# Expert numbers of four sorted blocks loaded by one register load, in place of one load a block

## The chip, the cores and the metric

One core of a Trainium2 chip runs the kernel. The metric is device time in microseconds of one execution, the median of several. Engines are named as in the profile: PE is the tensor engine (PEld its weight loads, PEldq or PEq its sequencer's own instructions), DVE the vector engine, ACT the scalar engine, POOL the GpSimd engine, SP the engine that issues most DMAs.

## The reference

The kernel computes one decoder layer on 64 sequences of 64 tokens of width 128: self-attention, cross-attention and a mixture of experts, each followed by a residual sum and a normalisation. The change lies in the last part. Each token goes through one shared expert and through the two of eight routed experts with the largest gates:

```python
gates = jax.nn.sigmoid(xf @ Wg)
vals, idx = jax.lax.top_k(gates, TOP_K)
vals = vals / vals.sum(axis=-1, keepdims=True)
w = jnp.zeros((T, E), x.dtype).at[jnp.arange(T)[:, None], idx].add(vals)
shared = jax.nn.silu(xf @ Ws1) * (xf @ Ws3) @ Ws2
h = jax.nn.silu(jnp.einsum('td,edf->tef', xf, We1)) * jnp.einsum('td,edf->tef', xf, We3)
routed = jnp.einsum('tef,efd,te->td', h, We2, w)
out = (shared + routed) / (N_SHARED + TOP_K)
```

Only the experts that a token has chosen are computed: tokens are sorted by expert first.

## The kernel before

The layer is written by hand, engine by engine, with semaphores. Self-attention and cross-attention take the first 470 us or so. The tokens are cut into two halves of 18 and 14 tiles of 256 rows' choices (SPLIT, L399). For each half, VectorE works out where each chosen token belongs when sorted by expert, and `block_experts` (L549) writes into one row of integers, `rt0_expert` or `rt1_expert`, which expert each sorted block of 128 rows belongs to. There are 43 blocks in the first half and 35 in the second (BLOCKS, L400), enough for any input. POOL scatters the rows to DRAM in sorted order (L561), SP loads them back in chunks of up to 8 blocks (CHUNKS, L401; L925), and writes each finished chunk's result back to DRAM (`keep`, L930), from where POOL gathers it token by token (L1710).

The expert stage is one loop over n on TensorE (L1235). Its 110 blocks are 10 shared ones (a tile of the tokens, through the shared expert), then the 78 routed ones, then 22 shared ones. Iteration n does, in this order: the three products of `up` for block n (L1159 to L1161), the load of the expert number for block n + 1 (`expert`, L1131), `drain`, which in the first iterations holds work left over from cross-attention and the sorting sums of the second half, the two products of `down` for block n - 2 (L1180, L1181), the transpose of the rows of block n + 2 (`rows_in`, L1148) and the transposes of the hidden values of block n - 1 (`turn_hidden`, L1170). Each engine takes its instructions in the order in which they are written.

Between them ScalarE copies the transposed rows (L1613), takes the SiLU (L1619) and copies the transposed hidden values (L1625), which `down` waits for through the semaphore ff_ht. VectorE takes the low parts of the rows (L1385), multiplies (L1392) and takes the result of `down`, into the sorted rows (L1398) or the sum of a shared block (L1403). `down` waits for VectorE's last take through the semaphore ff_y (L1176).

The weights of all nine experts lie in SBUF. A routed block's number is loaded into a register of TensorE's sequencer, checked to lie between 0 and 8, and the products' weight addresses are computed from it by register operations in front of L1159, L1160, L1180 and L1181. A shared block has the number 8 from the start, so it has neither a load nor register operations.

Of the kernel before, what the change touches and what calls it, by code (L numbers as in the profile page):

```python
# [33 lines left out]
E, FF = 8, 256  # L34
# [362 lines left out]

STEPS = PAIRS // 2
SPLIT = (18, 14)  # L399
BLOCKS = tuple((n * P * 2 + E * (P - 1)) // P for n in SPLIT)  # L400
CHUNKS = (((0, 7), (7, 15), (15, 23), (23, 31), (31, 39), (39, BLOCKS[0])), ((0, 8), (8, 16), (16, 24), (24, 32), (32, BLOCKS[1])))  # L401
COUNTED = 13
# [9 lines left out]
def routing_constants(sb):  # L412

    most, blocks = max(SPLIT), max(BLOCKS)
    r = {"gate": sb("rt_gate", [P, PAIRS, E]), "keep": sb("rt_keep", [P, most, E]), "ones": sb("rt_ones", [P, P]),
# [8 lines left out]
def routing_half(sb, sem, n, x, y):  # L424

    tiles, first = SPLIT[n], sum(SPLIT[:n])
    h = {"x": x, "y": y, "size": tiles, "tiles": slice(first, first + tiles), "blocks": BLOCKS[n]}
    h.update({k: sb(f"rt{n}_" + k, [P, tiles, E]) for k in ("sel", "pick")})
# [3 lines left out]
    h["ranks"] = sb(f"rt{n}_ranks", [P, 2 * E])  # L432
    h["expert"] = sb(f"rt{n}_expert", [P, BLOCKS[n]], I32)
    h.update({k: sem(f"rt{n}_" + k) for k in ("cleared", "sent", "gates", "l_exp", "r_sums", "ranked", "y_out")})
# [134 lines left out]
def prepare(nc, sem, const, sa, banks, raw, wu, bq_row, colsum, bv, bu, w_in, b_in, cuts, y_bias, stats, mean, var, rstd, power,  # L569
# [126 lines left out]
    def on_pool(pool):  # L696
# [33 lines left out]
        def between(i):  # L730
# [18 lines left out]
            if i == 27:  # L749
                pool.wait_ge(s["rt"], 9)  # L750
                nc.gpsimd.tensor_scalar(r["full"][:, :], r["block"][:, 0:max(SPLIT)], float(P), None, ALU.mult).then_inc(s["rt"], 1)

# [38 lines left out]
def expert_memory(sb):  # L791

    m = {"rows": [[sb(f"ff_rows{n}_{c}", [P, hi - lo, D]) for c, (lo, hi) in enumerate(CHUNKS[n]) if n or c] for n in range(2)]}
    m["back"] = [sb(f"ff_back{n}", [P, 2, SPLIT[n], D]) for n in range(2)]
    return m

def cross_and_experts(nc, sem, const, sa, pr, load_first, load_rest, m, fm, total, ps, ctx, cn, cn_in, act, mean, rstd, ident, wqk, wvu, bk, y_bias, power, eps, one, ff,
# [25 lines left out]

    ROUTED = sum(BLOCKS)
    N = ROUTED + PAIRS
    LAST = [range(0, FRONT), range(FRONT, 23), range(23, 29), range(29, 32)]
    first_total = m["first_total"]
    ROUTED_AT = [FRONT + BLOCKS[0] + 8 + (8 * t + 4) // 5 for t in range(SPLIT[0])]
    ROUTED_AT += [ROUTED + max(FRONT + 6 + (9 * u + 4) // 5, SPLIT[0] + 2 + u) for u in range(SPLIT[1])]  # L830
# [6 lines left out]
    def shared(n):  # L837
        if n < FRONT:
            return n
        return n - ROUTED if n >= FRONT + ROUTED else None  # L840
# [62 lines left out]
    def where(n):  # L903
        half, b = (0, n - FRONT) if n < FRONT + BLOCKS[0] else (1, n - FRONT - BLOCKS[0])
        c = [hi > b for _, hi in CHUNKS[half]].index(True)
        return half, c, b - CHUNKS[half][c][0], b

    def source(n):
        if shared(n) is not None:
            return act[:, shared(n), :]  # L910
        half, c, at, _ = where(n)
        return rows[half][c][:, at, :]

    with nc.Block() as block:
# [62 lines left out]
        def _(pe):  # L977
# [153 lines left out]
            def expert(n):  # L1131
                if shared(n) is not None:
                    return E
                half, _, _, b = where(n)
                if b == 0:
                    pe.wait_ge(halves[half]["gates"], SORTED)
                return pe.value_load(halves[half]["expert"][0:1, b:b + 1], min_val=0, max_val=E)

            def rows_in(n):
                if shared(n) is None:  # L1140
                    half, c, at, _ = where(n)
                    if at == 0:
                        pe.wait_ge(x_in[half][c], 16)
                if n == 0:
                    pe.wait_ge(s["v"], 4 * STEPS)
                else:
                    pe.wait_ge(f["lo"], n)
                nc.tensor.transpose(ps_x[:, 0:P], source(n), ident[:, :]).then_inc(f["xt_ps"], 1)  # L1148
# [82 lines left out]
            turn_prob(STEPS - 1, 0, late_bank, free_late)  # L1231
            pe.wait_ge(w2_in, 48)
            rows_in(1)
            e = {0: expert(0)}
            for n in range(N + 2):  # L1235
                if n < N:
                    up(n, e[n])
                if n + 1 < N:
                    e[n + 1] = expert(n + 1)
                drain(n)  # L1240
                if n >= 2:
                    down(n - 2, e[n - 2])
                if n + 2 < N:
                    rows_in(n + 2)
                if 1 <= n <= N:
                    turn_hidden(n - 1)
# [625 lines left out]
```

## Time and profile before

| what | value |
|---|---|
| time, median of 3 runs | 687.96 us (687.85 to 688.5) |
| the profiled execution's own time | 688.02 us |
| its span in the profile | 686.3 us |
| PE busy | 640.5 us, 93% of the span |
| DVE, ACT, POOL busy | 542.9, 414.7, 314.9 us |

The span runs from the first to the last instruction in the profile; the time adds what lies around it. The 1.7 us between them is taken to stay. Loads into registers, checks, register operations and waits of a sequencer are not counted as busy; a query for their line shows them. Matmul durations overlap, since matmuls are pipelined: the distance between two starts is what counts.

### The profile page before, as it was taken

The numbers are of one execution on the slowest core, as the hardware profiler recorded it, in microseconds if no ns is written. First come the engines' busy times: TensorE is split into PE (matmuls) and PEld (weight loads), VectorE is DVE, ScalarE is ACT, GpSimd is POOL, SyncE is SP. The second block draws the span as 40 slices with busy tenths as digits, with TensorE's granted clock in tenths as the row PEclk, the third lists the DMA queues.
The fourth block names the chain that finished last, engine by engine and source line by source line (L and its number), as shares of the span: only waits on it lengthen the run. The fifth ranks groups of instructions, "written<-read, shape, count | busy, mean of one in ns | idle before, by whom it ended". The sixth has DMA issues, their size and how long they took to land.

```text
span 686.3 us, 25727 instructions
## 1 busy us (share of the span) xinstructions
PE 640.5 (93%) x10344; PEld 545.1 (79%) x10344; DVE 542.9 (79%) x1406; ACT 414.7 (60%) x978; POOL 314.9 (46%) x320
## 2 busy tenths in 40 slices
PE   6999999999899999999999999998979999999990
PEld 3777777778799999999999988997857777777870
DVE  7899999974698877887797999876585555787887
ACT  3677776652666666666666665666556555565650
POOL 4457666534443224332222214777317601774671
PEclk9999999997999999999999999999999999999995
DMA  8222121000400000000000000111513362333133
GB/s 264 85 64 64 47 64 53 4 2 26 109 11 26 25 26 25 26 3 10 11 10 11 10 11 18 36 33 37 156 42 91 101 165 55 84 84 89 52 93 100
DMA packets 52066, 38.10 MB, mean 56 GB/s; under 512 B 3952, under 2 KB 48496, under 8 KB 51952
## 3 DMA queue, kind: packets, MB, share of 16 engines
q1 hardware_dynamic: 47856, 28.07, 14.3%
q0 software_dynamic: 4096, 8.40, 4.2%
q8 instruction: 86, 1.41, 0.9%
q14 instruction: 28, 0.23, 0.1%
HBM read 19.94 MB, written 16.52 MB: 53 GB/s over the span
## 4 chain that ended last, share of the span: by engine, by line
PE 80%; DVE 15%; ACT 2%; issue 2%; ACTq 0%; POOL 0%; DVEq 0%; POOLq 0%
PE banks L1180 5%; PE banks L1029 5%; PE banks L1002 5%; PE banks L170 5%; PE banks L1003 4%; PE banks L1004 4%; PE banks L226 4%; PE banks L1039 3%; PE banks L1161 3%; PE banks L1050 3%; PE banks L1159 3%; PE banks L147 3%; PE banks L1160 3%; PE banks L1181 3%; PE banks L1170 3%; DVE ca_top L1276 3%
## 5 line engine op out<-in xcount | busy, mean ns | idle before, releaser
L1686 POOL TENSOR_TENSOR ca_prob<-ca_prob,ca_rsum 128x1024 f32<-128x1024 f32 x32 | 60.9, 1904 | 162.8 <-DVE ca_rsum L1288 162.8
L322 POOL TENSOR_TENSOR sa_prob<-sa_logit,sa_top 128x512 f32<-128x512 f32 x64 | 65.4, 1043 | 57.2 <-DVE sa_top L270 54.2
L1710 POOL DMA_INDIRECT ff_back<-y_sorted,rt_pos x64 | 61.1, 954 | 63.0 <-DMA y_sorted<-ff_rows 44.1
L1392 DVE TENSOR_TENSOR ff_hidden<-ff_gated,banks 128x256 f32<-128x256 f32 x110 | 46.2, 420 | 48.4 <-ACT ff_gated L1619 47.5
L561 POOL DMA_INDIRECT x_sorted<-act,rt_pos x64 | 62.1, 971 | 42.2 <-DVE rt_pos L546 24.0
L1002 PE MATMUL banks<-ca_t_hi,ca_wqk 128*128 128x256 f32 x256 | 78.1, 305 | 3.5 <-issue 2.0
L1003 PE MATMUL banks<-ca_t_hi,ca_wqk 128*128 128x256 f32 x256 | 73.4, 287 | 0.0
L1004 PE MATMUL banks<-ca_t_lo,ca_wqk 128*128 128x256 f32 x256 | 73.2, 286 | 0.0
L1180 PEld LDWEIGHTS banks<-w,ff_ht 128*128 128x128 f32 x220 | 32.8, 188 | 41.0 <-issue 32.6
L1556 ACT ACTIVATE ca_o<-banks 128x512 fp32r<-128x512 f32 x64 | 34.8, 595 | 50.6 <-PE banks L1050 50.6
L1619 ACT ACTIVATE ff_gated<-banks 128x256 f32<-128x256 f32 x110 | 42.2, 384 | 32.9 <-PE banks L1161 32.8
L1276 DVE TENSOR_REDUCE ca_top<-banks 128x8 f32<-128x512 f32 x64 | 41.0, 683 | 25.2 <-PE banks L1029 25.1
L1180 PE MATMUL banks<-w,ff_ht 128*128 (+1 forms) x220 | 51.8, 317 | 9.0 <-issue 3.5
L371 ACT ACTIVATE sa_pt<-banks 128x512 f32<-128x512 f32 x64 | 34.8, 595 | 39.6 <-PE banks L226 39.6
L1613 ACT ACTIVATE ca_t_hi<-banks 128x128 fp32r<-128x128 f32 x110 | 30.5, 277 | 40.1 <-PE banks L1148 40.0
L1002 PEld LDWEIGHTS banks<-ca_t_hi,ca_wqk 128*128 128x128 f32 x256 | 49.7, 194 | 6.2 <-issue 2.2
L1293 DVE TENSOR_TENSOR ca_o<-banks,ca_o 128x512 fp32r<-128x512 f32 x64 | 41.1, 684 | 15.7 <-ACT ca_o L1556 15.5
L1159 PE MATMUL banks<-w_hi,ca_t_hi 128*128 (+1 forms) x110 | 52.7, 479 | 0.0
L1269 DVE TENSOR_TENSOR ca_qk<-banks,bk 128x512 f32<-128x512 f32 x64 | 43.1, 674 | 8.9 <-PE banks L1004 7.5
L1003 PEld LDWEIGHTS banks<-ca_t_hi,ca_wqk 128*128 128x128 f32 x256 | 49.8, 195 | 0.0
L1004 PEld LDWEIGHTS banks<-ca_t_lo,ca_wqk 128*128 128x128 f32 x256 | 49.6, 194 | 0.0
L264 DVE TENSOR_TENSOR sa_logit<-banks,table 128x1024 f32<-128x1024 f32 x32 | 39.2, 1225 | 12.2 <-PE banks L147 12.2
(222 smaller groups left out, 1959.1 us busy)
## 6 DMA issues: line engine op xcount, KB each, us to landing
x_sorted<-zeros SPq DMA_DIRECT2D x9, 512.0 KB, 3.0
ff_rows<-x_sorted SPq DMA_DIRECT2D x8, 512.0 KB, 6.1
y_sorted<-ff_rows SPq DMA_DIRECT2D x8, 512.0 KB, 3.3
ca_cn<-in_ctx SPq DMA_DIRECT2D x16, 128.0 KB, 2.2
ca_w_raw<-in_L_ffn_We SPq DMA_DIRECT2D x16, 128.0 KB, 2.2
w<-in_L_ffn_We SPq DMA_DIRECT2D x2, 512.0 KB, 5.3
x_sorted<-act,rt_pos POOLq DMA_INDIRECT x64, 2.2
ff_back<-y_sorted,rt_pos POOLq DMA_INDIRECT x64, 2.6
```

Source lines behind the costliest of these rows:

```text
L322: nc.gpsimd.tensor_tensor(heads(prob[:, i % 2, part]), heads(logit[:, i % 2, part]), over_keys(top[:, i % 2, hs]), ALU.subtract).then_inc( ...
L561: nc.gpsimd.indirect_dma_start(h["x"], bass.IndirectOffsetOnAxis(h["pos"][:, k, at:at + 1], 0), act[:, t, :], None).then_inc(h["sent"], 16)
L1002: nc.tensor.matmul(to, hi[:, w], x_hi, start=True, stop=False)
L1003: nc.tensor.matmul(to, lo[:, w], x_hi, start=False, stop=False)
L1004: ins = nc.tensor.matmul(to, hi[:, w], x_lo, start=False, stop=True)
L1159: nc.tensor.matmul(u, x_hi, w_hi, start=True, stop=False)
L1180: nc.tensor.matmul(y, ht[:, n % 2, 0:P], w2[:, ds(e, 1), 0, :], start=True, stop=False)
L1269: nc.vector.tensor_tensor(k[:, 2 * n:2 * n + 2, :], bank("k", n)[:, :].rearrange("p (c t) -> p c t", c=2), over_keys(bk[:, 2 * n:2 * n + 2 ...
L1276: nc.vector.tensor_reduce(top[:, p, 8 * side:8 * side + 8], heads(ps_s[side][:, :]), AX.X, ALU.max).then_inc(s["top"], 1)
L1392: nc.vector.tensor_tensor(hidden[:, n % 2, :], gated[:, n % 2, :], ps_u[n % 2][:, FF:2 * FF], ALU.mult).then_inc(f["mul"], 1)
L1686: nc.gpsimd.tensor_tensor(heads(prob[:, p, :]), heads(prob[:, p, :]), over_keys(rsum[:, p, :]), ALU.mult).then_inc(s["norm"], 1)
L1710: nc.gpsimd.indirect_dma_start(back[half][:, kth, t, :], None, h["y"], bass.IndirectOffsetOnAxis(h["pos"][:, kth, t:t + 1], 0)).then_inc(h ...
```

## The change

At every fourth block of a half, one load fills four registers with the numbers of this block and the next three (three at the end of each half, where 43 and 35 leave three). The blocks between take theirs from the registers.

```diff
+PE_ENGINE = mybir.EngineType.PE
...
                 if b == 0:
                     pe.wait_ge(halves[half]["gates"], SORTED)
-                return pe.value_load(halves[half]["expert"][0:1, b:b + 1], min_val=0, max_val=E)
+                if b % 4 == 0:
+                    numbers = halves[half]["expert"][0:1, b:min(b + 4, BLOCKS[half])]
+                    _, loaded[half] = nc.values_load_multi_w_load_instructions(numbers, engines=(PE_ENGINE,), min_val=0, max_val=E)
+                return loaded[half][b % 4]
...
+            loaded = {}
             e = {0: expert(0)}
```

The order of instructions changes on TensorE alone. First, a block whose number isn't the first of four, in the first half. Names are the program's: w_hi and w_lo are the up weights, w the down weights; "ISA x2" behind the load is the pair that checks a number, an ISA row elsewhere a register operation. Before, TensorE has:

```order
L1161 MATMUL banks<-w_hi,ca_t_lo 128x512
L1137 TENSOR_LOAD rt_expert
L1137 ISA x2
L1180 ISA [waits ff_y,ff_ht]
L1180 MATMUL banks<-w,ff_ht 128x128
L1181 ISA
L1181 MATMUL banks<-w,ff_ht 128x128
```

And now, where line numbers of this part are four higher (L1184 is the former L1180, L1140 the load):

```order
L1165 MATMUL banks<-w_hi,ca_t_lo 128x512
L1184 ISA [waits ff_y,ff_ht]
L1184 MATMUL banks<-w,ff_ht 128x128
L1185 ISA
L1185 MATMUL banks<-w,ff_ht 128x128
```

The load and its check are gone; the wait of `down` follows the last product of `up` directly.

Second, the place of a fourth block, on TensorE in the same loop, as it stands now (before, it is like the first list above):

```order
L1165 MATMUL banks<-w_hi,ca_t_lo 128x512
L1140 TENSOR_LOAD rt_expert
L1140 ISA x8
L1184 ISA [waits ff_y,ff_ht]
L1184 MATMUL banks<-w,ff_ht 128x128
L1185 ISA
L1185 MATMUL banks<-w,ff_ht 128x128
```

One load is followed by four pairs of checks, eight instructions in place of two, ahead of the same `down`. There are 20 loads in place of 78, each a single instruction; 18 of them have four pairs behind them and two have three.

## Rows read from the trace of the kernel before

**Rows 1.** The page, parts 1 and 4: busy time, the chain's shares.

```profile
PE 640.5 (93%) x10344; PEld 545.1 (79%) x10344; DVE 542.9 (79%) x1406; ACT 414.7 (60%) x978; POOL 314.9 (46%) x320
...
PE 80%; DVE 15%; ACT 2%; issue 2%; ACTq 0%; POOL 0%; DVEq 0%; POOLq 0%
```

**Rows 2.** Timeline, one routed block: start us, us, engine, instruction, [idle before <-releaser].

```profile
521.56 0.38 PE L1170 MATMUL banks<-ident,ff_hidden 128*128 128x128 f32 x2
...
521.70 0.47 PE L1159 MATMUL banks<-w_hi,ca_t_hi 128*128 x1
...
521.98 0.38 ACT L1625 ACTIVATE ff_ht<-banks 128x256 f32<-128x256 f32 x1
...
522.49 0.30 PEld L1180 LDWEIGHTS banks<-w,ff_ht 128*128 128x128 f32 x2 [0.29 <-issue]
...
523.29 0.48 PE L1159 MATMUL banks<-w_hi,ca_t_hi 128*128 x1
```

**Rows 3.** Line L1137, whole span: duration ns min/median/max, first and last start.

```profile
L1137 PEldq TENSOR_LOAD <-rt_expert x78: 296/302/983, 494.4 to 628.6; - x78
L1137 PEldq FUSED_REGOPS  x78: 151/151/165, 494.9 to 629.0; - x78
L1137 PEldq SEQ_ASSERT  x78: 18/18/24, 495.1 to 629.2; - x78
```

**Rows 4.** Line L1137 in 521.88:521.89, the first hundredth that shows this instruction.

```profile
L1137 PEldq FUSED_REGOPS  x1: 151/151/151, 521.9 to 521.9; - x1
```

**Rows 5.** Line L1176 in 522.17:522.18, the first hundredth that shows this wait.

```profile
L1176 PEldq EVENT_SEMAPHORE  x1: 51/51/51, 522.2 to 522.2; - x1
```

**Rows 6.** Timeline of PE after the last load: starts of L1159.

```profile
631.93 0.48 PE L1159 MATMUL banks<-w_hi,ca_t_hi 128*128 128x512 f32 x1
...
633.53 0.48 PE L1159 MATMUL banks<-w_hi,ca_t_hi 128*128 128x512 f32 x1
...
636.63 0.48 PE L1159 MATMUL banks<-w_hi,ca_t_hi 128*128 128x512 f32 x1
...
638.15 0.47 PE L1159 MATMUL banks<-w_hi,ca_t_hi 128*128 128x512 f32 x1
```

**Rows 7.** Timeline, 556:557.6: SP's write of a finished chunk.

```profile
556.99 0.37 SPq L930 DMA_DIRECT2D y_sorted<-ff_rows  x1
```

**Rows 8.** Line L1137 in 517:519, 557.5:559 and 618:619.5, its loads.

```profile
L1137 PEldq TENSOR_LOAD <-rt_expert x1: 983/983/983, 517.7 to 517.7; - x1
...
L1137 PEldq TENSOR_LOAD <-rt_expert x1: 937/937/937, 558.0 to 558.0; - x1
...
L1137 PEldq TENSOR_LOAD <-rt_expert x1: 909/909/909, 618.4 to 618.4; - x1
```

**Rows 9.** Timeline of PE, starts of L1159 around the first two of these loads.

```profile
517.91 0.48 PE L1159 MATMUL banks<-w_hi,ca_t_hi 128*128 x1
...
520.10 0.48 PE L1159 MATMUL banks<-w_hi,ca_t_hi 128*128 x1
...
558.14 0.48 PE L1159 MATMUL banks<-w_hi,ca_t_hi 128*128 x1
...
560.28 0.48 PE L1159 MATMUL banks<-w_hi,ca_t_hi 128*128 x1
```

**Rows 10.** Waits of PE in 490:516: us in total, times, longest.

```profile
PE banks L1180 <- DVE ff_total L1403: 2.2, 2, 1.4
PE banks L1180 <- DVE x_first L1398: 1.3, 2, 0.9
```

**Rows 11.** Line L1159 in 513:633, its register operation.

```profile
L1159 PEldq FUSED_REGOPS  x70: 46/46/46, 514.3 to 629.9; - x70
```

**Rows 12.** Timeline of POOL, 637:639.

```profile
637.88 1.02 POOL L1710 DMA_INDIRECT ff_back<-y_sorted,rt_pos  x1 [10.64 <-DMA y_sorted<-ff_rows]
```

**Rows 13.** Windows, the routed stretch: us, busy by engine, PEclk, DMA share, GB/s.

```profile
511.40:635.10 123.70, 119.47 (x737) 92.82 (x738) 79.51 (x280) 72.18 (x220) 63.39 (x66) 1.00 0.34 94
```

## The prediction, made before the changed kernel was run

> **What bounds the kernel now.** I read the page's busy line and chain first. [rows 1] TensorE is busy 93% of a 686.3 us span and holds 80% of the chain that ended last, so a change in TensorE's instruction stream lands on the path unless a wait covers it. The changed line sits in the expert stage, 110 blocks of 128 rows, of which the 78 routed ones load an expert number.
>
> Second, the timeline of one routed block. [rows 2] From one L1159 start to the next, 521.70 to 523.29, are 1.59 us. Inside, the transposes L1170 end at 521.94, ScalarE's copy L1625 runs from 521.98 to 522.36, and L1180 starts its weights at 522.49 after an idle 0.29 us. What ends that wait last is the copy: the block is a loop of L1170, L1625, L1180, L1181, L1148 and L1170 again, and a delay in front of L1180 goes round the loop in full, because the next L1170 stands behind it.
>
> Third, the line of the load, L1137. [rows 3] It has three instructions on TensorE's sequencer per block: a TENSOR_LOAD (median 302 ns), a FUSED_REGOPS of 151 ns and a SEQ_ASSERT of 18 ns, the two that check 0 <= number <= 8; 78 of each. The page counts none of them as busy, so their cost shows only in what starts after them. Narrow windows give their places in that block: the check begins at 521.88 [rows 4], the next sequencer instruction, the wait of L1176, at 522.17 [rows 5]. One check therefore takes 0.29 us of the sequencer, though the records are 151 + 18 = 169 ns long. The Trainium skill (Perfetto Trace Analysis, Sequencer-only Instruction) says that such a record holds only the execution, without wait and decode; by the records alone the check term below would be 8.8 us instead of 15.1. The gap in rows 4 and 5 decides for the larger.
>
> **How much room there is.** Two rows agree. After the last load the blocks still run with routed weights for a while, without any load: L1159 at 631.93 and 633.53, 1.60 us apart [rows 6]. So a normal load, 0.64 us from 521.53 [rows 3, 5], is hidden behind L1625; removing it gains nothing. (Shared blocks, without register addresses, take 1.52, 636.63 to 638.15 [rows 6]; that is the register addressing, which stays.) Room is bounded from the other side by late loads: SyncE sends a chunk of y at 556.99 [rows 7] and the load at 558.0 takes 937 ns instead of 302 [rows 8], 0.635 more; its block lasts 558.14 to 560.28, 2.14 us [rows 9], 0.545 over 1.595. So about **0.09 to 0.10 us** of sequencer time is free per block, and what goes beyond reaches the path one for one.
>
> **The change, part by part.**
>
> *Loads removed.* Blocks 43 + 35 in groups of four need 11 + 9 = 20 loads: 18 of four numbers and 2 of three. 58 loads go. Normal ones were hidden: 0. Late ones were not: in the first half four loads, for blocks 11, 19, 27 and 35, fall into a y transfer, 983 ns the first and 937 the last of them [rows 8], with blocks of 2.19 and 2.14 us [rows 9], about 0.55 each over 1.595. None of these is a fourth block: **-2.2 us**. The late loads of the second half (the last takes 909 ns [rows 8]) are for blocks 0, 4, 12, 20 and 28, all multiples of four: they stay.
>
> *Checks moved.* All 78 remain, but a group's four stand in one run, ahead of the down products of the block before. (Lines here are those of the kernel before.) On the sequencer behind them are L1180 and L1181 (down), L1148, L1170 and the next up products; waiting for those are VectorE's L1403 or L1398 and ScalarE's L1613. The blocks without load have sequencer time left, but it can't be saved up: the instruction behind is L1180's register operation, which waits for the copy of that very block. Three further checks are 3 x 0.29 = 0.87 us, two are 0.58. The first two groups lie beside other waits of L1180, 1.4 + 0.8 us for L1403 and 0.4 + 0.9 for L1398 [rows 10], that swallow the delay; I count them at nothing (if that cover failed: 2 x (0.87 + 0.6 - 0.35) = 2.2). Left are 16 x 0.87 + 2 x 0.58 = **+15.1**. Less the free 0.10 in the 13 groups whose load is not already late: **-1.3**.
>
> *Loads widened.* No row shows a load of more than one number. Below, one trip brings all four: 0. Above, every number is a full load: 0.298 each. 16 x 3 + 2 x 2 = 52 further numbers on the path, so 0 to 15.5 us. That the time is a trip to memory, and not the sequencer's work, the late loads show: same instruction, three times as long while a transfer runs. Its own work is nearest to the other register instructions of this stage, 46 ns [rows 11] to 151 ns [rows 3], which leaves 0.15 to 0.25 for a trip. I take one trip a number, 0.20 each: 52 x 0.20 = **+10.4**. The Trainium skill (Runtime: NRT & Kernel Launch, Instruction fetch mechanics) states about 200 ns per register, in bulk too; an estimate by that page gives the same 10.4, against 0 if the four came together, and no run here shows it yet.
>
> *What follows.* The stage's end moves, and POOL with it: its second return gather already waits 10.64 us for the last y transfer [rows 12], so it and the output behind it start later by the whole delay. The granted clock stays 1.00 in the stage [rows 13], which has stalls of 0.5 us now; I count no change of it.
>
> Sum: -2.2 + 15.1 - 1.3 + 10.4 = **+22.0 us**. The profiled execution took 688.02 us (span 686.3, 1.7 around it), 0.06 over the median of 687.96, so the forecast is **710.0 us**.
>
> **Rivals.**
>
> *One trip.* The four numbers lie side by side in one partition, so one access could fetch them. Against it: with 302 ns for four bytes the load looks like a plain word read. Then 688.0 + 11.6 = 699.6; to 704 if further numbers cost up to 0.08. Chance 0.28.
>
> *The sequencer saves up* (the other side: faster). If it could run past the copy's wait in blocks without a load, a group needs less sequencer time than now: three loads of 0.35 are gone, the checks are as many. Nothing would stall, only the four late loads go: 688.0 - 2.2 = 685.8. It decides whether L1180's register operation holds what is behind it; against it, the late loads, whose 0.635 us became 0.545 of block time. Chance 0.05.
>
> *Later checks are short.* If 151 ns holds a wait for the loaded value, later checks would be like a 46 ns operation, 0.18 with the same gaps. 52 x 0.18 - 1.3 - 2.2 gives +5.9 and, with one trip, 693.9. Against it: 151 ns is minimum and median of 78, behind loads of 296 to 983 [rows 3]. Chance 0.05.
>
> *Dearer.* Each number a full 0.298, and the first two groups not covered: 715.1 + 2.2 = 717.3. Chance 0.07.
>
> **How the numbers follow.** The forecast, with 0.15 to 0.25 per number 707.4 to 712.6, has 0.55. The range reaches down to the one-trip case with a little for a cheaper check, 698.0, and up to most of the dearer one, 716.0; it leaves out some 0.15. A measurement of this kernel tells about 0.2% (1.4 us) from no change. Slower by more: forecast, one trip, short checks and dearer, 0.95, less a little for mishaps: 0.93. Faster: 0.05. Between: 0.02.
>
> **What would show it.** In the profile after: 20 loads and 78 checks; at every fourth block a load, then checks 0.29 us apart, and L1180 with an idle of about 1.4 us, ended by issue; the three blocks between at 1.59 as now; blocks of about 2.95 us where the load is; the load's duration gives the 0.20 directly (0.9 us for four). No load of over 0.9 us from a transfer in the first half. It would be wrong if blocks with a load stay near 1.6 (saving up), or if four numbers take 0.3 us (one trip), or if checks behind the first are under 0.2 us.

## The result and the profile after

The changed kernel takes 702.12 us (median of four runs, 700.62 to 702.16) against 688.04 us of the kernel before on the same chip: ratio 1.0198, 95% interval 1.0181 to 1.0216. It is slower by 14.1 us, inside the range given, 8 us below the point forecast. The profiled execution has a span of 700.4 us against 686.3.

The page's busy line and chain after, which answer to [rows 1]:

```profile
PE 641.3 (92%) x10344; PEld 545.0 (78%) x10344; DVE 543.4 (78%) x1406; ACT 414.7 (59%) x978; POOL 314.8 (45%) x320
...
PE 79%; DVE 14%; issue 4%; ACT 2%; ACTq 0%; POOL 0%; DVEq 0%; POOLq 0%
```

No engine works noticeably longer (PE 641.3 us against 640.5); what grew is "issue", from 2% to 4% of the chain, time in which an engine waits for nothing that the profile shows. To find its place, the windows view is asked for three stretches of the expert loop, cut at the same blocks in both kernels: the sorting waits (up of blocks 9 to 17), the rest of the first half (17 to 52) and the second half (52 to 90). The first number behind the window is its length. The kernel before:

```profile
494.66:512.81 18.15, 14.06 (x91) 11.12 (x89) 15.23 (x56) 10.32 (x27) 1.09 (x2) 1.00 0.33 79
512.81:571.53 58.72, 56.87 (x354) 44.17 (x352) 31.57 (x108) 34.50 (x105) 25.81 (x27) 1.00 0.39 108
571.53:635.12 63.59, 61.84 (x383) 47.88 (x382) 46.58 (x169) 37.53 (x114) 36.49 (x38) 1.00 0.31 83
```

The changed kernel, same view:

```profile
494.48:513.47 18.99, 14.38 (x92) 10.98 (x90) 15.52 (x56) 10.32 (x27) 1.10 (x2) 1.00 0.30 73
513.47:577.45 63.98, 57.17 (x353) 44.21 (x352) 31.77 (x107) 34.49 (x105) 25.79 (x27) 1.00 0.35 99
577.45:649.31 71.86, 62.04 (x384) 47.94 (x382) 46.91 (x169) 37.50 (x114) 36.37 (x38) 1.00 0.28 73
```

The stretches grew by 0.8, 5.3 and 8.3 us, together 14.4: the whole loss lies here, at a granted clock of 1.00 in both. Now the line of the load, for [rows 3] (min/median/max, first and last start):

```profile
L1140 PEldq FUSED_REGOPS  x78: 146/146/165, 494.8 to 640.0; - x78
L1140 PEldq SEQ_ASSERT  x78: 18/18/24, 495.0 to 640.2; - x78
L1140 PEldq TENSOR_LOAD <-rt_expert x20: 328/464/997, 494.2 to 638.6; - x20
```

20 loads and 78 checks, as built. A load of four numbers takes as little as 328 ns, where a load of one took 302. And a block with a load in the timeline, which answers to [rows 2] (start, us, engine, instruction, idle before):

```profile
520.68 0.48 PE L1163 MATMUL banks<-w_hi,ca_t_hi 128*128 x1
...
520.96 0.38 ACT L1630 ACTIVATE ff_ht<-banks 128x256 f32<-128x256 f32 x1
...
521.23 0.40 PE L1165 MATMUL banks<-w_hi,ca_t_lo 128*128 x1
...
522.35 0.30 PEld L1184 LDWEIGHTS banks<-w,ff_ht 128*128 128x128 f32 x2 [1.16 <-issue]
...
523.14 0.48 PE L1163 MATMUL banks<-w_hi,ca_t_hi 128*128 x1
```

ScalarE's copy, L1630, is done at 521.34, yet L1184 starts its weights at 522.35; before, the two were 0.13 us apart. The block lasts 2.46 us. Its check run in narrow windows (line L1140, then L1180, each in the first hundredth that shows it, 521.26:521.27 and 522.14:522.15):

```profile
L1140 PEldq FUSED_REGOPS  x1: 151/151/151, 521.3 to 521.3; - x1
```
```profile
L1180 PEldq EVENT_SEMAPHORE  x1: 51/51/51, 522.1 to 522.1; - x1
```

From the second check at 521.26 to the wait behind the fourth at 522.14 are 0.88 us, 0.29 for each of three: the price forecast from [rows 4, 5]. The waits of PE over 516 to 645 us show the same as a total:

```profile
PE banks L1184 <- issue: 15.9, 17, 1.4
```

In the kernel before the same view, for 516 to 635 us, gives:

```profile
PE banks L1180 <- issue: 3.4, 8, 0.5
```

The growth, 12.5 us, is nearly all of the last two stretches' 13.5. POOL's second gather, for [rows 12], starts 14.2 us later:

```profile
652.07 1.02 POOL L1715 DMA_INDIRECT ff_back<-y_sorted,rt_pos  x1 [18.13 <-DMA y_sorted<-ff_rows]
```

### The profile page after: what moved, and what is told of

Read it like the earlier page. It is cut to its first block, busy times and chain, and to the rows that moved or that the text cites. A ratio compares the mean times of both kernels' runs of the same rounds, so it can differ in the third digit from the quotient of the medians.

```text
span 700.4 us, 25669 instructions
## 1 busy us (share of the span) xinstructions
PE 641.3 (92%) x10344; PEld 545.0 (78%) x10344; DVE 543.4 (78%) x1406; ACT 414.7 (59%) x978; POOL 314.8 (45%) x320
## 3 DMA queue, kind: packets, MB, share of 16 engines
q1 hardware_dynamic: 47856, 28.07, 14.1%
## 4 chain that ended last, share of the span: by engine, by line
PE 79%; DVE 14%; issue 4%; ACT 2%; ACTq 0%; POOL 0%; DVEq 0%; POOLq 0%
PE banks L1184 5%; PE banks L1030 5%; PE banks L1003 5%; PE banks L170 4%; PE banks L1004 4%; PE banks L1005 4%; PE banks L226 4%; PE banks L1040 3%; PE banks L1165 3%; PE banks L1163 3%; PE banks L1051 3%; PE banks L147 3%; PE banks L1164 3%; PE banks L1185 3%; PE banks L1174 3%
## 5 line engine op out<-in xcount | busy, mean ns | idle before, releaser
L1184 PEld LDWEIGHTS banks<-w,ff_ht 128*128 128x128 f32 x220 | 32.8, 188 | 53.5 <-issue 46.0
L1184 PE MATMUL banks<-w,ff_ht 128*128 (+1 forms) x220 | 51.8, 317 | 21.3 <-issue 16.6
```

Of the source, the lines that this page charges most:

```text
L1184: nc.tensor.matmul(y, ht[:, n % 2, 0:P], w2[:, ds(e, 1), 0, :], start=True, stop=False)
```

## The experiments

Theory A was that the run of checks costs, one for one beyond 0.10 us of room; B that the wide load costs; C that every grouped load has a fixed price. Expectations are in us of the kernel before at 688.0; on the chips of these runs it had a median of 686.7 in the first four and 687.3 in the second four, so ratios are compared.

**Checks at their own block.** The load of four stays as in the change, the checks go back to the blocks.

```diff
-                    _, loaded[half] = nc.values_load_multi_w_load_instructions(numbers, engines=(PE_ENGINE,), min_val=0, max_val=E)
-                return loaded[half][b % 4]
+                    _, loaded[half] = nc.values_load_multi_w_load_instructions(numbers, engines=(PE_ENGINE,))
+                return nc.s_assert_within(loaded[half][b % 4], 0, E)
```

> Loads as in the changed kernel (20 of up to four numbers), but each number is checked at its own block, so that no run of checks stands anywhere. Theory A (the run of checks costs: 0.29 us of the sequencer for each further check, one for one beyond 0.10 us of room; further numbers in a load cost about 0.01 us each): the three blocks without load stay at 1.59 us, the block with the load too unless its load is late; 688.0 - 2.2 for the four late loads of the first half + 0.7 for longer loads = 686.5 us. Rival B (the widened load costs, by further numbers or by being hit by other transfers): the loss stays, 698 us or more. Rival C (a fixed cost of every grouped load, whatever the checks): 702 us.

Measured: 685.91 us, ratio 0.998 (0.9967 to 0.9993); A's 686.5 is a ratio of 0.9978. The loss of the change is gone, with the same 20 loads and the same 78 checks. Its lines, loads and checks:

```profile
L1140 PEldq TENSOR_LOAD <-rt_expert x20: 329/390/983, 494.4 to 624.0; - x20
```
```profile
L1141 PEldq FUSED_REGOPS  x78: 151/151/165, 494.9 to 627.5; - x78
L1141 PEldq SEQ_ASSERT  x78: 18/18/24, 495.2 to 627.7; - x78
```

The timeline of PE, a block with a load at 519.56 and two without:

```profile
519.56 0.48 PE L1163 MATMUL banks<-w_hi,ca_t_hi 128*128 x1
521.16 0.47 PE L1163 MATMUL banks<-w_hi,ca_t_hi 128*128 x1
522.75 0.48 PE L1163 MATMUL banks<-w_hi,ca_t_hi 128*128 x1
```

1.60 and 1.59 us: the load of four (337 ns here) with one check fits where the load of one did. B and C fall as the cause of the loss.

**No checks, loads of four and of one.** Both leave the check of the number out.

```diff
-                    _, loaded[half] = nc.values_load_multi_w_load_instructions(numbers, engines=(PE_ENGINE,), min_val=0, max_val=E)
+                    _, loaded[half] = nc.values_load_multi_w_load_instructions(numbers, engines=(PE_ENGINE,), min_val=0, max_val=E, skip_runtime_bounds_check_because=...)
```

> The changed kernel without any check. A: the block with the load has 0.29 us more room, so late loads cost 0.29 less each: 686.5 - 5 x 0.29 - 0.6 = about 684.5 us. B: 698 us or more. C: 702 us.

> The kernel before without any check: one load a block. A: normal blocks stay at 1.595 us (load and check were hidden), the nine late loads cost 0.29 us less each: 688.0 - 2.6 = 685.4 us. If the sequencer's time were on the path in every block: 688.0 - 78 x 0.29 = 665.4 us. If checks take no time ahead of the wait: 688.0 us.

Measured: loads of four 684.12 us, ratio 0.9947 (0.9931 to 0.9964), where A's number is 0.9949. Loads of one 685.79 us, ratio 0.9981 (0.9967 to 0.9996), where A's is 0.9962, just outside; the routed stretch of its profile is 2.7 us shorter (137.8 against 140.5 in the profile of the kernel before, from the starts of up of blocks 9 and 90), as expected. So the profile puts the miss outside the stage: in this kernel's runs 1.8 to 2.8 us lie around the span, where the kernel before has 1.7; the rest stays open. The run excludes that a check is on the path in every block (665.4), and the loads of four show the loss of the change gone a second way, by leaving the checks out.

**Four numbers at every block.** This prices the wide load alone; each block checks the one number that it uses.

```diff
-                if b % 4 == 0:
-                    numbers = halves[half]["expert"][0:1, b:min(b + 4, BLOCKS[half])]
+                at = min(b, BLOCKS[half] - 4)
+                numbers = halves[half]["expert"][0:1, at:at + 4]
...
+                return nc.s_assert_within(loaded[half][b - at], 0, E)
```

> A load of four numbers at every block, of which one is used and checked at once: 78 widened loads, nothing else changed against the kernel before. A: loads of 330 to 345 ns, inside the 0.10 us of room; some hit by transfers, 0.02 us a load on average: 688 to 690 us. B with 0.20 us a further number: 78 x (0.60 - 0.10), 727 us; with 0.08: 699 us.

Measured: 721.19 us, ratio 1.0497 (1.0481 to 1.0513), B's first number almost, although the checks at their own block had refuted B for the change. The line of the load in five narrow windows, for blocks 29 to 33 of the first half in order, shows why:

```profile
L1140 PEldq TENSOR_LOAD <-rt_expert x1: 999/999/999, 557.6 to 557.6; - x1
L1140 PEldq TENSOR_LOAD <-rt_expert x1: 1003/1003/1003, 559.8 to 559.8; - x1
L1140 PEldq TENSOR_LOAD <-rt_expert x1: 997/997/997, 562.1 to 562.1; - x1
L1140 PEldq TENSOR_LOAD <-rt_expert x1: 333/333/333, 564.4 to 564.4; - x1
L1140 PEldq TENSOR_LOAD <-rt_expert x1: 998/998/998, 566.0 to 566.0; - x1
```

The load whose first number is that of block 32, a multiple of four, takes 333 ns, the others 1.00 us: three further numbers at (1.00 - 0.30) / 3 = 0.23 us each. So two prices exist, and the changed kernel has the cheap one for its groups of four. The changed kernel's two groups of three take 773 and 772 ns, two further numbers at 0.235 each.

**The same with the list moved by four bytes.** Is it the address, or the place in the loop?

```diff
-    h["expert"] = sb(f"rt{n}_expert", [P, BLOCKS[n]], I32)
+    h["expert"] = sb(f"rt{n}_expert", [P, BLOCKS[n] + 1], I32)[:, 1:]
```

> The run with four numbers loaded at every block, with the list of numbers moved by one number (4 bytes) in SBUF. In that run the loads of blocks 0, 4, 8, ... took 333 ns and the three others 1000 ns. D (an aligned group of 16 bytes is read at once, any other load number by number, 0.23 us each further): now the loads of blocks 3, 7, 11, ... take 333 ns, those of 0, 4, 8 take 1000 ns; time as before, 721 us. E (it goes by the place in the loop, not by the address): still blocks 0, 4, 8.

Measured: 719.3 us in its single run. The loads of blocks 30 to 34, same view:

```profile
L1140 PEldq TENSOR_LOAD <-rt_expert x1: 997/997/997, 560.3 to 560.3; - x1
L1140 PEldq TENSOR_LOAD <-rt_expert x1: 335/335/335, 562.6 to 562.6; - x1
L1140 PEldq TENSOR_LOAD <-rt_expert x1: 999/999/999, 564.3 to 564.3; - x1
L1140 PEldq TENSOR_LOAD <-rt_expert x1: 1002/1002/1002, 566.5 to 566.5; - x1
L1140 PEldq TENSOR_LOAD <-rt_expert x1: 997/997/997, 568.8 to 568.8; - x1
```

**Groups of two and of eight.** The change with another group size; checks stand in runs of two and of eight. The edit for eight (for two, 2 stands in place of 8):

```diff
-                if b % 4 == 0:
-                    numbers = halves[half]["expert"][0:1, b:min(b + 4, BLOCKS[half])]
+                if b % 8 == 0:
+                    numbers = halves[half]["expert"][0:1, b:min(b + 8, BLOCKS[half])]
...
-                return loaded[half][b % 4]
+                return loaded[half][b % 8]
```

> Groups of two, each with its two checks in a run, 40 loads. D: a pair isn't a group of 16 bytes, so each load takes 0.302 + 0.235 = 0.54 us; 36 groups off the sorting waits x (0.29 + 0.235) - 31 x 0.10 - 2.2 = +13.6, 701.6 us. D2 (8 aligned bytes are read at once too): loads of 0.31 us, +5.5, 693.5 us. C (0.9 us for every grouped load): 36 x 0.9 - 2.2 = +30, 718 us.

> Groups of eight, each with its eight checks in a run, 11 loads, two of three numbers. D1 (only a load of exactly four is read at once): 0.302 + 7 x 0.235 = 1.95 us a load; 8 x (2.03 + 1.65 - 0.10) + 2 x 0.95 - 3.9 = +26.6, 714.6 us. D2 (two groups of 16 bytes, read one after the other): loads of 0.36 to 0.57 us, +13.8 to +15.5, 702 to 703.5 us. C (0.9 us a grouped load): 8 x 0.9 - 3.9 = +3.3, 691.3 us.

Measured: groups of two 701.98 us, ratio 1.0211 (1.0183 to 1.0238); D's 701.6 is a ratio of 1.0198. Two of its loads, between 519 and 525 us:

```profile
L1140 PEldq TENSOR_LOAD <-rt_expert x2: 538/539/540, 521.0 to 524.6; - x2
```

Eight aligned bytes are not read at once. Groups of eight: 713.15 us, ratio 1.037 (1.0338 to 1.0402), near D1's time and yet not by D1. Its loads between 525 and 578 us:

```profile
L1140 PEldq TENSOR_LOAD <-rt_expert x3: 589/592/610, 529.9 to 562.9; - x3
```

That fits two groups of 16 bytes at 0.29 us each, D2's mechanism just above the top of its bound (0.57), which made 703.5 us; about 10 us were not expected. The windows of the same run, the block with a load and what follows it, twice (length, busy of PE, PEld, DVE, ACT, POOL, granted clock):

```profile
529.94:534.46 4.52, 2.27 (x13) 1.79 (x12) 1.33 (x5) 1.03 (x4) 3.60 (x4) 0.88 0.19 62
534.46:537.00 2.54, 2.54 (x12) 2.25 (x11) 0.79 (x4) 1.01 (x3) 1.93 (x3) 0.55 0.15 52
563.04:566.84 3.80, 1.74 (x14) 1.27 (x12) 1.14 (x5) 0.99 (x3) 0.00 (x0) 1.00 0.00 0
566.84:571.42 4.58, 4.58 (x23) 3.96 (x21) 1.73 (x6) 2.03 (x6) 0.00 (x0) 0.63 0.30 81
```

At 563.04 the block lasts 3.80 us, what the sum gives: 1.595 + 2.03 + 0.29 - 0.10 = 3.82. But PE is busy for 1.74 us of it, and behind it the granted clock is 0.63 over the next two blocks, that is mostly the lower level, 1.2 GHz: 4.58 us in place of 3.19. After 529.94 the fall begins inside the block. The stage of this run has nine blocks with a load of eight; at six of them the clock falls so, in the changed kernel at none. At the other three (at 514.66, 585.13 and 634.54) it stays at 1.00, though the one at 585.13 has the longest wait of all, 3.2 us; so the length of a stall alone does not decide, and what does is not shown. The blocks that follow the loads account for some 6 us of the eight's miss. Another 1.3 us lie in the sorting waits, where the first group was counted at nothing (19.50 us against 18.15), and the rest in blocks with a load that were themselves longer than expected, in three of which the fall begins inside.

**Four numbers, loaded two blocks ahead.** Built from what the runs had shown: checks at their block, aligned groups, and the loads at a block where no y transfer runs.

```diff
+                def load(half, b):
...
+                    _, loaded[half, b] = nc.values_load_multi_w_load_instructions(numbers, engines=(PE_ENGINE,))
...
+                if b % 4 == 2:
+                    following = (half, b + 2) if b + 2 < BLOCKS[half] else (half + 1, 0)
+                    if following[0] < 2:
+                        load(*following)
+                return nc.s_assert_within(loaded[half, b - b % 4][b % 4], 0, E)
```

> Numbers checked at their own block, and each group of four loaded two blocks earlier, where no y transfer runs (those fall on blocks 3 and 0 of four). A (a run of checks and late loads are all that costs): no late load in either half, no run of checks; 688.0 - 2.2 - 2.4 + 0.7 for the two loads of three numbers = 684.1 us. Rival (the transfers follow the loads, or the loads are late wherever they stand): as the run with checks at use, 686 us.

Measured: 682.33 us, ratio 0.9933 (0.991 to 0.9955); A's 684.1 is 0.9943. It beats both kernels, the one before by 0.7%. Its loads, and all waits of PE on anything from 511 to 632 us:

```profile
L1140 PEldq TENSOR_LOAD <-rt_expert x20: 328/332/777, 492.4 to 615.2; - x20
```
```profile
PE banks L1191 <- issue: 0.5, 2, 0.2
PE banks L1191 <- DVE x_first L1410: 0.2, 1, 0.2
```

The median load is 332 ns, the 777 is a load of three, and of the 3.4 us of "issue" 0.5 are left: the late loads were a matter of where a load stands. Its routed stretch is 4.7 us shorter than before (135.8 against 140.5), nearly all of the 5.0 us between the medians.

## Why the prediction was right and where it was not

*Checks moved, +15.1.* Right in mechanism and price: 0.29 us a check, ahead of L1184's wait, and the blocks without a load don't save anything up. The Trainium skill's rule is that a sequencer's record holds the execution alone (Perfetto Trace Analysis, Sequencer-only Instruction). The trace agrees: 169 ns of records, 0.29 us from one check to the next. Putting the checks back at their blocks took the whole loss away.

*Room of 0.10 us, -1.3.* Right: a normal load with its check fits, and what is later reaches the block one for one.

*Late loads of the first half, -2.2.* Right: no load of the first half is over 0.8 us after, those of the second half stay (959, 635, 962, 962 and 997 ns). That the y transfer is what delays them is argued from their coincidence; that they go away when the load stands elsewhere is shown by the last run.

*Loads widened, +10.4.* This step failed by its size, and by the prediction's own sign: it was to be wrong "if four numbers take 0.3 us (one trip)", and they do. "I take one trip a number, 0.20 each" is true of a load that isn't aligned (0.23) and of groups of three (0.235 each); but 18 of the 20 loads here fill 16 aligned bytes, and those take 328 to 343 ns when nothing interferes, 0.01 us a further number. Against the kernel before, load by load, the 18 groups of the last two stretches grew by 1.25 us in the first half, 0.46 of it the group of three, and 0.73 in the second, 0.46 of it the group of three: +2.0 in place of 10.4. Some groups of four in the first half took 404 to 545 ns, while POOL's scatters or the chunk loads ran; that these transfers delayed them is argued from their coincidence, not shown. The rival "one trip" had the cause of the lower time, and its price (0 to 0.08 a number) was right for the groups of four; it fits 702.1 us best, with some luck, since the groups of three and the second group of the sorting waits, 1.7 us, were in none of its terms. The Trainium skill has 200 ns per register, in bulk too, said of the register loads that the runtime injects (Runtime: NRT & Kernel Launch, Instruction fetch mechanics). The unaligned loads here come near it, at 230 a further number, and the aligned ones do not, at 10; there the measurement decides.

*The first two groups, counted at nothing.* Half right: the sorting waits swallowed the first, whose block and the next take 4.26 us where they took 4.25, but not the second, where a block of 1.91 us became 2.80; +0.8 us in the stretch of [rows 10].

The sum with what was measured: 15.1 - 1.3 - 2.2 + 2.0 + 0.8 = 14.4 us, the 14.4 of the windows. Part of this fit is luck: stretch by stretch the same terms give 5.7 us where 5.3 were measured, and 7.9 where 8.3 were. The check run at 521.26 refutes the rival "later checks are short", and the block of 2.46 us around it "the sequencer saves up". The range held because its low end had been the one-trip case.

## What to carry to other kernels

Instructions of a sequencer that the page doesn't count as busy have a room, up to the next wait of the engine; keep them spread so that each block's share fits into it, since a run of them in one block is paid in full and what other blocks have left over is lost. Of the 58 loads cut, the 54 hidden ones gained nothing and the four late ones 2.2 us, while the checks moved into runs cost some 14 us after the room. When a profile shows only one size of an operation, carry both prices and measure the other size early: here one run with four numbers at every block would have told them apart.

## What had not been expected of the hardware

A load of four numbers into TensorE's registers from SBUF took 0.33 us when they filled 16 aligned bytes and 1.00 us when they began 4, 8 or 12 bytes further; two numbers took 0.54 (at multiples of 8 bytes), three from an aligned start 0.77, eight aligned ones 0.59. The late loads point the same way: at blocks 0, 12, 20 and 28 of the second half one number took 909 to 945 ns in the kernel before and an aligned four 959 to 997 in the changed one, but a pair 1484 to 1517 with groups of two, and at block 0 the eight took 1518. So the aligned four is delayed like one access, the pair and the eight like more than one; this is argued, not tested by itself.

And at six of the nine loads of eight, each with a stall of about 2 us or more, the granted clock fell to its lower level (0.55 and 0.63 on average in the two windows above), which it did at none of the changed kernel's stalls, the longest of 1.4 us.
